# Group norm and a fire block on Trainium2: the squeeze's bias shift as eight small matmuls, the expand weights prepared by three engines

## The chip, the cores and the metric

The kernel runs on one core of a Trainium2 chip. The time is device time in microseconds (us) from one execution of the whole program; each execution computes everything once. Engines are named as in the profile: PE is TensorE's matmul, PEld its weight load (beside PE), DVE is VectorE, ACT ScalarE, POOL GpSimd, SP SyncE, which here only starts DMAs. Each engine runs its own list of instructions in order, and they meet in semaphores.

## The reference

x has 32 images of 512 channels and 56x56 pixels, in float32. It is normalised in 32 groups of 16 channels (no scale, no offset), goes through a fire block, and the result is added to x:

```python
def _gn(v, G=32, eps=1e-5):
    B_, C_, H_, W_ = v.shape
    g = v.reshape(B_, G, C_ // G, H_, W_)
    m = jnp.mean(g, axis=(2, 3, 4), keepdims=True)
    s = jnp.var(g, axis=(2, 3, 4), keepdims=True)
    return ((g - m) / jnp.sqrt(s + eps)).reshape(v.shape)

def _L0_conv_ref(x, squeeze_w, squeeze_b, expand1x1_w, expand1x1_b, expand3x3_w, expand3x3_b):
    s = jax.nn.relu(jnp.einsum('oc,nchw->nohw', squeeze_w, x) + squeeze_b[None, :, None, None])
    e1 = jax.nn.relu(jnp.einsum('oc,nchw->nohw', expand1x1_w, s) + expand1x1_b[None, :, None, None])
    e3 = jax.lax.conv_general_dilated(s, expand3x3_w, window_strides=(1, 1), padding=((1, 1), (1, 1)), dimension_numbers=('NCHW', 'OIHW', 'NCHW'))
    e3 = jax.nn.relu(e3 + expand3x3_b[None, :, None, None])
    return jnp.concatenate([e1, e3], axis=1)

x = x + _L0_conv_ref(_gn(x), ...)
```

The squeeze makes 64 channels of 512, each expand makes 256 of 64.

## The kernel before

**The norm goes into the squeeze.** The image itself is never normalised. The squeeze's weights `wsq_raw` (128 partitions, 4 chunks of channels, 64 outputs) are multiplied by each channel's 1/std to give `wsq`, and what the mean takes away is a shift of the squeeze's bias, the sum over channels of `wsq` times the mean. For an image: DVE takes statistics of 392-pixel pieces (L625) and joins them (L630); PE averages over a group with a 128x128 matrix, `averager` (L271); DVE takes the spread of the channels' means (L644 to L647); PE averages it too (L275); DVE, ACT (square root, L408) and DVE again make 1/std (L652 to L660) and `wsq` (L662). Then DVE multiplies `wsq` by the means (`shift_parts`, L667) and adds over the four chunks (`shift_terms`, L669), PE sums over partitions with two matmuls against a column of ones, one for each half of the output partitions (L280), and DVE subtracts the result from the bias (L675). The counter `norm_step` numbers these steps, 14 an image.

**The halves.** An image is handled as an upper and a lower half of 28 rows. The squeeze (L263) puts the upper half's 64 channels on partitions 0 to 63 and the lower half's on 64 to 127, a quarter of a half at a time, in four groups of 8 matmuls. ACT unloads each (L419, and L424 for the row at the border) to `rows`. PE's third group waits for the first to be unloaded, since there are two banks.

**The expands.** Each number is split into a rounded part (high) and the rest (low), for rows, planes and weights, and three products of them are summed. The 3x3 works on planes that are sums and differences of rows (SUM, DIFF, UPPER, LOWER): DVE makes them of two inputs each (L685, L686, L689), ACT rounds them (`p_high`, L431), DVE takes the rest (`p_low`, L696). PE multiplies them into the banks `shared`, `even` and `odd` (L295), and the 1x1's tiles into the same banks (L316). DVE adds even (L726) and odd (L733) results into `stage` and sets the banks free, ACT adds bias and relu (L459; L451 for the 1x1), and POOL adds x (L557, L549).

**The order of the work** is written out by hand in each engine's `period`, one period an image: while image i is in its expands, the statistics and the norm of image i + 1 run beside it, and PE makes image i + 1's squeeze ahead of image i's last quarter. In the first period DVE has five more chunks of statistics than in a later one (20 pieces, between `combine(i, 1, 1)` and `low(i, 1, 0)`), because nothing had taken them before.

**Ahead of the first period** the expands' weights are prepared. They land in the buffer of image 1, in places that the last three loads of image 1 need later; SP holds these back until `weights_ready`. POOL alone forms the plane weights (two sums, a difference, two halvings and a negation), rounds them and takes the rest (L593 to L611), and PE waits for `weights_ready` ahead of its first expand.

Of the kernel before, what the change touches and what calls it, by code (L numbers as in the profile page):

```python
# [12 lines left out]
P = 128  # L13
EPS = 1e-5
# [5 lines left out]
NORM_STEPS = 14  # L20
# [5 lines left out]
def fire_kernel(nc, x, squeeze_w, squeeze_b, expand1_w, expand3_w, expand_b, group_mean, out):  # L26
# [36 lines left out]
    with ExitStack() as ctx:  # L63
# [29 lines left out]
        shift_parts = sb("shift_parts", [P, KC, S])  # L93
        shift_terms = sb("shift_terms", [P, S])
        ones = sb("ones", [P, 1])
# [54 lines left out]
        ones_set = sem("ones_set")  # L150
        borders_zeroed = sem("borders_zeroed")
        weights_step = sem("weights_step")
# [49 lines left out]
        both_sum = w_stage[:, 7, BC:BC + KS * E]  # L202

# [3 lines left out]
        def _(sp):  # L207
# [17 lines left out]
            sp.wait_ge(weights_ready, 1)  # L225
# [29 lines left out]
        def _(pe):  # L255
# [17 lines left out]
            def group_spread(i):  # L273
                pe.wait_ge(norm_step, i * NORM_STEPS + 4)
# [122 lines left out]
            pe.wait_ge(ones_set, 1)  # L397
# [3 lines left out]
            pe.wait_ge(weights_ready, 1)  # L401
# [3 lines left out]
        def _(act):  # L405
            def root(i):
                act.wait_ge(norm_step, i * NORM_STEPS + 5)
                act.activation(std[:, :], variance, ACT.Sqrt).then_inc(std_done, 1)  # L408
# [120 lines left out]
            act.wait_ge(consts_landed, 5 * 16)  # L529
            act.wait_ge(borders_zeroed, 1)  # L530
# [8 lines left out]
        def _(pool):  # L539
# [49 lines left out]
            pool.memset(ones[:, :], 1.0).then_inc(ones_set, 1)  # L589

            above, centre, below = (w3_raw[:, dy, :] for dy in range(KS))
# [4 lines left out]
            pool.wait_ge(weights_step, 1)  # L596
            pool.tensor_tensor(both_sum, outer_sum, centre, ALU.add).then_inc(weights_step, 1)
            pool.wait_ge(weights_step, 2)
            pool.tensor_tensor(outer_sum, outer_sum, centre, ALU.subtract).then_inc(weights_step, 1)
            pool.wait_ge(weights_step, 3)  # L600
            pool.tensor_scalar(both_sum, both_sum, 0.5, None, ALU.mult)
            pool.tensor_scalar(outer_sum, outer_sum, 0.5, None, ALU.mult)
            pool.tensor_scalar(below, below, -1.0, None, ALU.mult).then_inc(weights_step, 1)
            pool.wait_ge(weights_step, 4)
            for n, src in ((SUM, both_sum), (DIFF, outer_sum), (LOWER, below)):
                last = pool.tensor_copy(w3_high[:, n, :], src)
            last.then_inc(weights_step, 1)
            pool.wait_ge(weights_step, 5)
            pool.tensor_tensor(w1_low[:, :], w1_raw, w1_high[:, :].bitcast(F32), ALU.subtract)
            for n, src in ((SUM, both_sum), (DIFF, outer_sum), (UPPER, above), (LOWER, below)):  # L610
                last = pool.tensor_tensor(w3_low[:, n, :], src, w3_high[:, n, :].bitcast(F32), ALU.subtract)  # L611
            last.then_inc(weights_ready, 1)
# [5 lines left out]
        def _(dve):  # L618
# [22 lines left out]
            def norm_means(i):  # L641
# [4 lines left out]
                step(i, 3, dve.tensor_scalar(inner_var[:, :], mean_ps[:, :, 1], EPS, None, ALU.add), True)  # L646
# [191 lines left out]
```

## Time and profile before

| | us |
|---|---|
| median of 3 runs | 1553.33 |
| lowest, highest | 1551.79, 1556.25 |
| the profiled execution, its own time | 1555.28 |
| its span, first to last instruction | 1553.5 |
| mean granted clock of TensorE, as a share of 2.4 GHz | 0.99 |

The profiled execution took 1.8 us more than its span, and 2.0 us more than the median. All readings below are from its trace, in us from the span's start; a busy share of an engine is a mean over all 32 images and the start, so single stretches are read instead. The clock that a row of the windows view shows is a share of 2.4 GHz: 0.50 is the lower level, 1.2 GHz.

### The profile page before, as it was taken

The page shows a single profiled execution, that of the slowest core. Times are in us where ns is not written, and L with a number is a line of the kernel's source. Part 1 is how long each engine was busy: PE and PEld are TensorE (multiplying, and loading weights), DVE is VectorE, ACT ScalarE, POOL GpSimd, SP SyncE. Part 2 cuts the span into 40 slices and gives each one's busy share as a digit, 9 for nine tenths or more (in the row PEclk, how much of TensorE's full clock was granted, in tenths as well). Part 3 has the DMA queues.
Part 4 walks back from the last instruction along what each step waited for, and adds up shares of the span by engine and source line. Part 5 has one row for each costly group of instructions (what it writes and reads, how often), then busy time and mean ns, then how long its engine had stood idle before and what let it go on. Part 6 is the DMA issues. An engine that isn't in the chain of part 4 may idle for free.

```text
span 1553.5 us, 37527 instructions
## 1 busy us (share of the span) xinstructions
PE 1484.7 (96%) x14208; PEld 1239.2 (80%) x14208; DVE 1262.9 (81%) x2304; ACT 813.4 (52%) x1057; POOL 1150.4 (74%) x603
## 2 busy tenths in 40 slices
PE   3599999999999999999999999999999999999997
PEld 1588789888889888888877889777788887888886
DVE  5888888888888888887888888888888888878853
ACT  0355555555555555555555555554555554545554
POOL 4777887777787777886677887577877776877777
PEclk9799999999999999999999999999999999999999
DMA  8288877787867788877788877688777788767734
GB/s 308 97 286 303 280 255 276 272 288 292 299 235 278 270 288 294 296 253 264 265 285 301 293 256 277 236 291 311 266 270 275 266 296 292 279 220 268 282 144 179
DMA packets 140613, 415.05 MB, mean 267 GB/s; under 512 B 8592, under 2 KB 8976, under 8 KB 140432
## 3 DMA queue, kind: packets, MB, share of 16 engines
q1 hardware_dynamic: 70800, 207.05, 39.5%
q10 hardware_dynamic: 69632, 205.54, 34.5%
q8 instruction: 120, 1.97, 0.5%
q14 instruction: 61, 0.50, 0.1%
HBM read 207.03 MB, written 205.52 MB: 266 GB/s over the span
## 4 chain that ended last, share of the span: by engine, by line
PE 86%; DVE 6%; POOL 3%; issue 2%; DMA 1%; SPq 1%; ACT 1%; POOLq 0%; DVEq 0%; ACTq 0%
PE odd L295 23%; PE squeeze L263 21%; PE even L295 20%; PE shared L295 13%; PE shared L316 4%; PE even L316 2%; PE odd L316 1%; DVE shift_terms L669 1%; DMA image<-expand_w_dram 1%; POOL stage L557 1%; DVE shift_parts L667 1%; DVE wsq L662 1%; PE squeeze L275 1%; PE squeeze L271 1%; POOL w_low L611 1%
## 5 line engine op out<-in xcount | busy, mean ns | idle before, releaser
L557 POOL TENSOR_TENSOR stage<-stage,image 128x784 f32<-128x784 f32 x256 | 513.0, 2004 | 293.8 <-ACT stage L459 293.8
L625 DVE BATCH_NORM_STATS2 pieces<-image 128x6 f32<-128x392 f32 x1024 | 496.2, 552 | 27.1 <-DMA image<-x_dram 25.6
L549 POOL TENSOR_TENSOR image<-e_kept,image 128x784 f32<-128x784 f32 x256 | 499.3, 1964 | 6.0 <-ACT e_kept L451 5.9
L459 ACT ACTIVATE stage<-stage,e_bias 128x784 f32<-128x784 f32 x256 | 243.1, 950 | 218.1 <-DVE stage L726 141.0
L263 PE MATMUL squeeze<-image,wsq 128*64 128x392 f32 x2048 | 346.2, 496 | 0.0
L263 PEld LDWEIGHTS squeeze<-image,wsq 128*64 128x64 f32 x2048 | 145.8, 138 | 179.5 <-issue 179.5
L295 PE MATMUL odd<-p_high,w_high 64*128 64x398 f32 x1536 | 275.0, 346 | 1.0 <-DVE stage L733 1.0
L295 PE MATMUL odd<-p_low,w_high 64*128 64x398 f32 x1536 | 270.9, 340 | 0.0
L295 PE MATMUL odd<-p_high,w_low 64*128 64x398 f32 x1536 | 270.6, 340 | 0.0
L451 ACT ACTIVATE e_kept<-shared,e_bias 128x784 f32<-128x784 f32 x160 | 146.6, 916 | 191.0 <-PE shared L316 165.8
L696 DVE TENSOR_TENSOR p_low<-planes,p_high 128x784 fp32r<-128x784 f32 x128 | 154.8, 1210 | 67.1 <-ACT p_high L431 65.8
L295 PE MATMUL even<-p_high,w_low 64*128 64x398 f32 x1152 | 206.4, 343 | 0.0
L295 PE MATMUL even<-p_low,w_high 64*128 64x398 f32 x1152 | 205.8, 342 | 0.0
L295 PE MATMUL even<-p_high,w_high 64*128 64x398 f32 x1152 | 205.3, 341 | 0.0
L542 POOL TENSOR_TENSOR s_low<-rows,s_high 128x784 fp32r<-128x784 f32 x64 | 120.5, 1882 | 75.8 <-ACT s_high L439 75.8
L295 PEld LDWEIGHTS odd<-p_high,w_high 64*128 64x128 f32 x1536 | 151.5, 185 | 12.0 <-DVE stage L733 7.1
L295 PE MATMUL shared<-p_high,w_high 64*128 64x398 f32 x768 | 140.4, 353 | 17.2 <-POOL w_low L611 15.2
L295 PEld LDWEIGHTS odd<-p_low,w_high 64*128 64x128 f32 x1536 | 150.7, 184 | 0.0
L295 PEld LDWEIGHTS odd<-p_high,w_low 64*128 64x128 f32 x1536 | 150.6, 184 | 0.0
L419 ACT ACTIVATE rows<-squeeze,sq_bias 128x392 f32<-128x392 f32 x128 | 75.3, 588 | 141.8 <-PE squeeze L263 141.8
L295 PE MATMUL shared<-p_high,w_low 64*128 64x398 f32 x768 | 135.9, 338 | 4.4 <-issue 4.4
L431 ACT ACTIVATE p_high<-planes 128x784 fp32r<-128x784 f32 x128 | 106.1, 856 | 59.0 <-DVE planes L686 55.1
(82 smaller groups left out, 2182.0 us busy)
## 6 DMA issues: line engine op xcount, KB each, us to landing
image<-x_dram SPq DMA_DIRECT2D x256, 784.0 KB, 7.2
out_dram<-image ACTq DMA_DIRECT2D x128, 784.0 KB, 5.7
out_dram<-stage ACTq DMA_DIRECT2D x128, 784.0 KB, 4.8
image<-expand_w_dram SPq DMA_DIRECT2D x2, 576.0 KB, 11.9
wsq_raw<-squeeze_w_dram SPq DMA_DIRECT2D x1, 128.0 KB, 13.1
image<-expand_w_dram SPq DMA_DIRECT2D x2, 64.0 KB, 12.9
averager<-group_mean_dram SPq DMA_DIRECT2D x1, 64.0 KB, 10.2
sq_bias_raw<-squeeze_b_dram SPq DMA_DIRECT2D x2, 0.2 KB, 10.0
```

The lines of the kernel that those rows point to most:

```text
L263: last = pe.matmul(bank[h * S:(h + 1) * S, 0:QC], wsq[:, k, :], images[b][:, k, h, q * QC:(q + 1) * QC], start=k == 0, stop=k == KC - 1)
L295: last = pe.matmul(banks[:, h, 0:RUN], w[half], layout[half, begin:begin + RUN], start=start and step == 0, stop=stop and step == len(todo ...
L316: last = pe.matmul(banks[:, h, 0:QC], w[half], layout[half, begin:begin + QC], start=step == 0, stop=step == len(todo) - 1)
L419: last = act.activation(rows[:, q * QROWS + 1:(q + 1) * QROWS + 1, :], src, ACT.Relu, bias=sq_bias[:, :])
L431: act.activation(plane_rows(p_high[g], group), planes[:, 2 * group:2 * group + 2, :, :].rearrange("p n r c -> p (n r) c"), ACT.Identity).t ...
L451: act.activation(e1_kept[j % 2][:, :, :], e1_banks(j)[:, :, 0:QC], ACT.Relu, bias=e_bias[:, c:c + 1]).then_inc(e1_relu, 1)
L459: act.activation(rows_of, rows_of, ACT.Relu, bias=e_bias[:, chunk:chunk + 1]).then_inc(e3_relu, 1)
L542: pool.tensor_tensor(s_low[g][:, :], band_rows(g), s_high[g][:, :].bitcast(F32), ALU.subtract).then_inc(s_low_done, 1)
L549: pool.tensor_tensor(res, e1_kept[j % 2][:, :, :], res, ALU.add).then_inc(e1_out, 1)
L557: pool.tensor_tensor(rows_of, rows_of, x_rows, ALU.add).then_inc(e3_out, 1)
L625: dve.bn_stats(pieces[:, k, 2 * q + h, :], images[b][:, k, h, q * QC:(q + 1) * QC]).then_inc(pieces_done, 1)
L696: dve.tensor_tensor(plane_rows(p_low[g], group), planes[:, 2 * group:2 * group + 2, :, :].rearrange("p n r c -> p (n r) c"), plane_rows(p_ ...
```

## The change

**The bias shift.** The four group means are copied from PSUM to an SBUF tile by one more DVE instruction (L640 of the changed kernel), DVE's product and its sum go, and PE multiplies each chunk of `wsq` by its column of means, four chunks by two halves, accumulating. An image has 13 steps in place of 14, and the square root and the spread matmul wait for numbers one higher. **The weights.** POOL only makes the two sums and the difference. ACT rounds all five weight tensors, with the factor (1, -1, 0.5, 0.5) in the same instruction, between its first square root and its first unload. DVE takes the rest, with the factor in one `scalar_tensor_tensor`, between the bias and its first `combine`. `weights_ready` counts to 5.

```diff
-NORM_STEPS = 14
+NORM_STEPS = 13
...
+        W3_FROM = [(UPPER, above, 1.0), (LOWER, below, -1.0), (SUM, both_sum, 0.5), (DIFF, outer_sum, 0.5)]
...
             def bias_shift(i):
-                pe.wait_ge(norm_step, i * NORM_STEPS + 13)
-                for h in range(HALVES):
-                    last = pe.matmul(shift_ps[h * S:(h + 1) * S], shift_terms[:, :], ones[:, :], start=True, stop=True)
+                pe.wait_ge(norm_step, i * NORM_STEPS + 12)
+                for k in range(KC):
+                    for h in range(HALVES):
+                        last = pe.matmul(shift_ps[h * S:(h + 1) * S], wsq[:, k, :], group_means_sb[:, k:k + 1],
+                                         start=k == 0, stop=k == KC - 1)
                 last.then_inc(shift_done, 1)
...
             root(0)
             act.wait_ge(consts_landed, 5 * 16)
+            act.wait_ge(weights_landed, 4 * 16)
+            act.activation(w1_high[:, :], w1_raw, ACT.Identity).then_inc(weights_high, 1)
+            for n, src, factor in W3_FROM:
+                if n == SUM:
+                    act.wait_ge(weights_summed, 2)
+                if n == DIFF:
+                    act.wait_ge(weights_summed, 3)
+                act.activation(w3_high[:, n, :], src, ACT.Identity, scale=factor).then_inc(weights_high, 1)
             act.wait_ge(borders_zeroed, 1)
...
             pool.wait_ge(weights_landed, 4 * 16)
-            pool.tensor_copy(w1_high[:, :], w1_raw)
-            pool.tensor_copy(w3_high[:, UPPER, :], above)
-            pool.tensor_tensor(outer_sum, above, below, ALU.add).then_inc(weights_step, 1)
...
+            pool.tensor_tensor(outer_sum, above, below, ALU.add).then_inc(weights_summed, 1)
+            pool.wait_ge(weights_summed, 1)
+            pool.tensor_tensor(both_sum, outer_sum, centre, ALU.add).then_inc(weights_summed, 1)
+            pool.wait_ge(weights_summed, 2)
+            pool.tensor_tensor(outer_sum, outer_sum, centre, ALU.subtract).then_inc(weights_summed, 1)
...
-                step(i, 3, dve.tensor_scalar(inner_var[:, :], mean_ps[:, :, 1], EPS, None, ALU.add), True)
-                step(i, 4, dve.tensor_tensor(off_square[:, :], off_mean[:, :], off_mean_ps, ALU.mult))
+                step(i, 3, dve.tensor_scalar(inner_var[:, :], mean_ps[:, :, 1], EPS, None, ALU.add))
+                step(i, 4, dve.tensor_copy(group_means_sb[:, :], mean_ps[:, :, 0]), True)
+                step(i, 5, dve.tensor_tensor(off_square[:, :], off_mean[:, :], off_mean_ps, ALU.mult))
...
-            def norm_shift(i):
-                wait(dve, shift_done, i)
-                step(i, 12, dve.tensor_tensor(shift_parts[:, :, :], wsq[:, :, :],
-                                              mean_ps[:, :, 0:1].broadcast_to([P, KC, S]), ALU.mult), True)
-                step(i, 13, dve.tensor_reduce(shift_terms[:, :], shift_parts[:, :, :].rearrange("p k o -> p o k"),
-                                              AXIS.X, ALU.add))
...
             norm_weights(0)
-            norm_shift(0)
             norm_bias(0)
+            dve.wait_ge(weights_high, 1)
+            dve.tensor_tensor(w1_low[:, :], w1_raw, w1_high[:, :].bitcast(F32), ALU.subtract).then_inc(weights_ready, 1)
+            for turn, (n, src, factor) in enumerate(W3_FROM):
+                dve.wait_ge(weights_high, turn + 2)
+                dve.scalar_tensor_tensor(w3_low[:, n, :], src, factor, w3_high[:, n, :].bitcast(F32),
+                                         ALU.mult, ALU.subtract).then_inc(weights_ready, 1)
             combine(0, 0, 0)
```

On PE, at the end of an image's 1x1 tiles, ahead of the next image's squeeze, before the change:

```order
L316 MATMUL shared<-s_high,w_high 128x392 x2
L316 MATMUL shared<-s_low,w_high 128x392 x2
L316 MATMUL shared<-s_high,w_low 128x392 x2
L280 MATMUL squeeze<-ones,shift_terms 64x1 x2
L263 MATMUL squeeze<-image,wsq 64x392 x32
```

and with it:

```order
L319 MATMUL shared<-s_high,w_high 128x392 x2
L319 MATMUL shared<-s_low,w_high 128x392 x2
L319 MATMUL shared<-s_high,w_low 128x392 x2
L282 MATMUL squeeze<-group_means,wsq 64x1 x8
L264 MATMUL squeeze<-image,wsq 64x392 x32
```

Eight matmuls of one column stand where two stood; the rest of the row is as it was.

On ACT, ahead of the first period, before the change (square root, then the four unloads of the first squeeze):

```order
L408 ACTIVATE std<-squeeze 128x4 [waits norm_step]
L419 ACTIVATE rows<-squeeze,sq_bias 128x392 [waits norm_step,squeeze_done,borders_zeroed,consts_landed]
L424 ACTIVATE rows<-squeeze,sq_bias 64x56
L419 ACTIVATE rows<-squeeze,sq_bias 128x392 [waits squeeze_done]
L424 ACTIVATE rows<-squeeze,sq_bias 64x56
```

and with it:

```order
L410 ACTIVATE std<-squeeze 128x4 [waits norm_step]
L533 ACTIVATE w_high<-image 128x256 [waits weights_landed,consts_landed]
L539 ACTIVATE w_high<-image 128x768 x2
L539 ACTIVATE w_high<-image 128x768 [waits weights_summed] x2
L421 ACTIVATE rows<-squeeze,sq_bias 128x392 [waits squeeze_done,norm_step,borders_zeroed]
L426 ACTIVATE rows<-squeeze,sq_bias 64x56
L421 ACTIVATE rows<-squeeze,sq_bias 128x392 [waits squeeze_done]
```

The first unload now stands behind five roundings, two of which wait for POOL.

## Rows read from the trace of the kernel before

**Rows 1.** The page: busy time by engine, and shares of the chain that ended last.

```profile
PE 1484.7 (96%) x14208; PEld 1239.2 (80%) x14208; DVE 1262.9 (81%) x2304; ACT 813.4 (52%) x1057; POOL 1150.4 (74%) x603
PE 86%; DVE 6%; POOL 3%; issue 2%; DMA 1%; SPq 1%; ACT 1%; POOLq 0%; DVEq 0%; ACTq 0%
```

**Rows 2.** Waits: who for whom, us in total, times, longest.

```profile
PEld squeeze L280 <- DVE shift_terms L669: 16.9, 31, 1.0
...
PE shared L295 <- POOL w_low L611: 15.2, 1, 15.2
...
PEld squeeze L271 <- issue: 8.2, 31, 0.3
PEld squeeze L275 <- issue: 7.9, 31, 0.3
```

**Rows 3.** Timeline of POOL, the start: start, us, instruction.

```profile
28.57 0.40 POOL L593 CAST w_high<-image 128x256 fp32r<-128x256 f32 x1 [22.10 <-DMA image<-expand_w_dram]
...
29.78 1.81 POOL L595 TENSOR_TENSOR image<-image 128x768 f32<-128x768 f32 x1
...
47.01 9.27 POOL L611 TENSOR_TENSOR w_low<-image,w_high 128x768 fp32r<-128x768 f32 x4
```

**Rows 4.** Timeline of PE, the start of the program.

```profile
27.66 13.45 PE L263 MATMUL squeeze<-image,wsq 128*64 128x392 f32 x64
56.33 0.70 PE L295 MATMUL shared<-p_high,w_high 64*128 64x398 f32 x2 [15.22 <-POOL w_low L611]
...
67.53 0.42 PE L316 MATMUL even<-s_high,w_high 64*128 64x392 f32 x2
...
69.24 0.45 PE L295 MATMUL shared<-p_high,w_high 64*128 64x398 f32 x2 [0.94 <-DVE p_low L696]
```

**Rows 5.** Timeline of DVE, the start.

```profile
41.77 0.57 DVE L685 TENSOR_TENSOR planes<-rows 128x392 f32<-128x392 f32 x1 [13.75 <-ACT rows L419]
...
43.36 1.59 DVE L689 TENSOR_TENSOR planes<-rows 128x784 f32<-128x784 f32 x1
44.88 3.00 DVE L696 TENSOR_TENSOR p_low<-planes,p_high 128x784 fp32r<-128x784 f32 x2
47.80 2.16 DVE L685 TENSOR_TENSOR planes<-rows 128x392 f32<-128x392 f32 x1
...
54.50 7.58 DVE L625 BATCH_NORM_STATS2 pieces<-image 128x6 f32<-128x392 f32 x16
...
66.39 0.96 DVE L726 TENSOR_TENSOR stage<-even,diff 128x784 f32<-128x784 f32 x1
```

**Rows 6.** Timeline of ACT, the start.

```profile
35.88 0.59 ACT L419 ACTIVATE rows<-squeeze,sq_bias 128x392 f32<-128x392 f32 x1 [1.70 <-PE squeeze L263]
36.48 0.30 ACT L424 ACTIVATE rows<-squeeze,sq_bias 64x56 f32<-64x56 f32 x1
...
43.48 0.86 ACT L431 ACTIVATE p_high<-planes 128x784 fp32r<-128x784 f32 x1 [0.99 <-DVE planes L686]
...
68.25 0.89 ACT L451 ACTIVATE e_kept<-shared,e_bias 128x784 f32<-128x784 f32 x1
```

**Rows 7.** The chain that ended last, an image in mid-run: start, us, what.

```profile
737.40 0.43 DVE wsq L662
...
737.85 0.43 DVE shift_parts L667
...
738.31 0.61 DVE shift_terms L669
```

**Rows 8.** Timeline of PE's weight loads around that image's shift.

```profile
738.96 0.20 PEld L280 LDWEIGHTS squeeze<-ones,shift_terms 128*64 128x64 f32 x4 [0.97 <-DVE shift_terms L669]
739.07 0.14 PEld L263 LDWEIGHTS squeeze<-image,wsq 128*64 128x64 f32 x2
```

**Rows 9.** Source view of L280, its matmuls: duration in ns, min/median/max.

```profile
L280 PE MATMUL squeeze<-ones,shift_terms x128: 197/217/264, 27.5 to 1488.9; 128*64 128x1 f32 x128
```

**Rows 10.** Windows: busy time of each engine, then PEclk, DMA share, GB/s.

```profile
43.30:56.30 13.00, 0.00 (x0) 0.00 (x0) 13.00 (x11) 1.71 (x2) 12.91 (x8) 0.50 0.00 1
56.30:60.40 4.10, 4.07 (x24) 4.06 (x26) 4.10 (x10) 0.67 (x1) 1.79 (x1) 0.50 0.64 206
...
992.20:995.70 3.50, 3.50 (x22) 3.50 (x24) 0.03 (x1) 1.64 (x3) 1.74 (x1) 0.51 0.16 21
...
1367.80:1374.60 6.80, 6.13 (x38) 6.16 (x40) 3.67 (x5) 3.96 (x5) 5.85 (x3) 0.50 0.16 21
```

**Rows 11.** The chain that ended last, around 990: start, us, what.

```profile
990.30 1.87 issue
```

More of the change, by code:

```diff
@@ L92, in fire_kernel @@
         wsq = sb("wsq", [P, KC, S])
-        shift_parts = sb("shift_parts", [P, KC, S])
-        shift_terms = sb("shift_terms", [P, S])
-        ones = sb("ones", [P, 1])
+        group_means_sb = sb("group_means", [P, KC])
         averager = sb("averager", [P, P])
@@ L149, in fire_kernel @@
         consts_landed = sem("consts_landed")
-        ones_set = sem("ones_set")
         borders_zeroed = sem("borders_zeroed")
-        weights_step = sem("weights_step")
+        weights_summed = sem("weights_summed")
+        weights_high = sem("weights_high")
         weights_ready = sem("weights_ready")
@@ L202, in fire_kernel @@
         both_sum = w_stage[:, 7, BC:BC + KS * E]
+        above, centre, below = (w3_raw[:, dy, :] for dy in range(KS))
+        W3_FROM = [(UPPER, above, 1.0), (LOWER, below, -1.0), (SUM, both_sum, 0.5), (DIFF, outer_sum, 0.5)]
         block = ctx.enter_context(nc.Block())
@@ L588, in _ @@
             pool.memset(rows[:, HROWS + 1, :], 0.0).then_inc(borders_zeroed, 1)
-            pool.memset(ones[:, :], 1.0).then_inc(ones_set, 1)
-            above, centre, below = (w3_raw[:, dy, :] for dy in range(KS))
             pool.wait_ge(weights_landed, 4 * 16)
-            pool.tensor_copy(w1_high[:, :], w1_raw)
-            pool.tensor_copy(w3_high[:, UPPER, :], above)
-            pool.tensor_tensor(outer_sum, above, below, ALU.add).then_inc(weights_step, 1)
[L596 to L612, printed above, removed]
+            pool.tensor_tensor(outer_sum, above, below, ALU.add).then_inc(weights_summed, 1)
[3 more added lines that the diff above has]
+            pool.tensor_tensor(outer_sum, outer_sum, centre, ALU.subtract).then_inc(weights_summed, 1)
             s_split_low(0, 0)
@@ L649, in norm_variance @@
+                step(i, 5, dve.tensor_tensor(off_square[:, :], off_mean[:, :], off_mean_ps, ALU.mult))
             def norm_variance(i):
                 dve.wait_ge(spread_done, i + 1)
-                dve.wait_ge(norm_step, i * NORM_STEPS + 4)
-                step(i, 5, dve.tensor_tensor(variance, inner_var[:, :], spread_ps, ALU.add), True)
+                dve.wait_ge(norm_step, i * NORM_STEPS + 5)
+                step(i, 6, dve.tensor_tensor(variance, inner_var[:, :], spread_ps, ALU.add), True)
@@ L661, in norm_weights @@
[L661 to L670 removed]
+                step(i, 7, dve.reciprocal(r0[:, :], std[:, :]), True)
@@ new lines, in norm_weights @@
+                step(i, 8, dve.tensor_tensor(r0_part, r0[:, :], variance, ALU.mult), True)
+                step(i, 9, dve.tensor_tensor(r0_miss, r0[:, :], r0_part, ALU.mult), True)
+                step(i, 10, dve.tensor_scalar(r0_fix, r0_miss, -0.5, 1.5, ALU.mult, ALU.add), True)
+                step(i, 11, dve.tensor_tensor(rstd[:, :, 0], r0[:, :], r0_fix, ALU.mult), True)
+                wait(dve, squeeze_done, i * QUARTERS)
+                step(i, 12, dve.tensor_tensor(wsq[:, :, :], wsq_raw[:, :, :], rstd.broadcast_to([P, KC, S]), ALU.mult))
```

19 lines of the change are left out of this document (5 added, 14 removed).

## The prediction, made blind

> **What bounds the kernel now.** I read the page first: PE is busy for 1484.7 of 1553.5 us and holds 86% of the chain that ended last [rows 1]. So only two things can move the time: work added to PE or taken from it, and idle time of PE. The waits view says where the idle time is. One wait is long, 15.2 us ahead of the first expand, for POOL's last weight tensor; and one is short but comes with each of the 31 later images, ahead of the shift matmuls, where the weight loads stand idle for 16.9 us in all [rows 2]. The change goes at both. For each I ask what is late next.
>
> Differences under 0.3% (4.7 us) can hardly be told from no change here.
>
> **The shift in images 1 to 31: the gain.** The 16.9 us are not all wait. Ahead of L271 and L275, where nothing is waited for, the weight loads also stand idle, 8.2 and 7.9 us in 31 times, 0.26 us each [rows 2]: that is what it costs PE to pass from the expands to the small matmuls. 16.9 - 8.1 = 8.8 us are wait. Does it go entirely? In the image shown, `wsq` is done at 737.83, and DVE's two instructions behind it take until 738.92; the shift's loads start at 738.96 after 0.97 us of idle time, so without a wait they would start at 738.96 - 0.97 + 0.26 = 738.25 [rows 7, 8]. `wsq` is 0.4 us ahead of that, so the whole wait goes. The copy of the means comes earlier, behind L646, in DVE's slack ahead of PE's spread matmul; an operation of four columns, it stands outside the part of the chain that follows that matmul. Cost: nothing; were it on the path, some 0.2 us an image, which the 0.4 us still cover.
>
> **The shift: the cost.** Two source matmuls (each recorded as two passes) occupy PE's loads from 738.96 to 739.07, when the squeeze's first load starts: 0.055 us a matmul [rows 8]. Six more are 0.33 us an image, 31 x 0.33 = 10.3 us. Below this I see no reason to go: the loads are of 64 columns as before. Above it there is one, priced as a rival. Net over the images: **8.8 - 10.3 = -1.5 us, a loss**. Releasing DVE 1.06 us earlier brings nothing: it then waits for the shift before L675, and nothing that PE needs stands there.
>
> **The start: when the weights are ready.** They land at 28.57 [rows 3]. POOL has three sums left, 1.81 us each with DVE idle, but 9.27 / 4 = 2.32 with DVE busy beside it [rows 3]. DVE's new low parts run beside them, so I take 2.32 plus 0.06 between: done at 28.57 + 7.1 = 35.7. ACT's last rounding takes 0.86 (as `p_high`, about the same size [rows 6]): 36.6. DVE's last low part, about 1 us: 37.6, against 56.3. So the weights are ready before the squeeze is unloaded, PE no longer waits for them, and SP's last three loads of image 1 go out 19 us earlier, long before DVE wants them.
>
> **The start: what ACT's detour costs.** PE's third squeeze group waits for the first unload. That group began at about 35.8 (the second unload starts at 35.88, when the second group is done [rows 6]). Now the first unload starts behind ACT's last rounding, at 36.6, and takes 0.59 + 0.30 [rows 6]: 37.5. The squeeze thus ends 1.7 us later, at 42.8 in place of 41.1 [rows 4].
>
> **The start: what is late next.** PE's first expand needs the first planes, then PE works for 67.53 - 56.33 = 11.2 us (with 4.1 us of it at the clock's lower level [rows 10]) until it needs bank `even`, which DVE frees with L726 [rows 4]. DVE: from 41.77 + 1.7 = 43.5, two L685/L686 of about 0.5, L689 1.6 (POOL's `s_low` beside it, as in the row), to 46.0; two low parts 1.1 and 1.0 (three us for two in the row with POOL busy throughout, 0.9 each for those with it idle): the first is out at 47.1, which starts PE, the second at 48.1. Three plane instructions in 1.9, 50.0; twenty pieces of statistics at 7.58 / 16 = 0.47 us, 59.5; a low part and the add, 1.9: **61.4, against 67.35** [rows 5]. PE, started at 47.1 instead of 56.3, is there at 58.3. So of the 9.2 us that PE's start moves, 3.1 are lost again to DVE. Behind L726, ACT's relu and unload of a 1x1 tile come before PE's next plane, the one at 69.24 [rows 4, 6]; that order stays, so the plane moves by the same **5.9 us**, to 63.3.
>
> Its bounds: with POOL at 1.81, ACT barely late (0.2 us), and DVE's planes undisturbed, 43.5 becomes 42.0, L689 and the low parts 0.9, and the add ends at 58.9: 8.5 us. If POOL's and DVE's instructions ran strictly in turn, POOL would need 5.6 + 2.3 = 7.9 us, 0.8 more than I took: 5.1 us.
>
> Two-input DVE instructions beside POOL do stretch: L685 took 0.57 at 41.77 and 2.16 at 47.80 [rows 5]. The Trainium skill (SBUF — State Buffer, "Who interferes with whom") says that a DVE instruction with two SBUF inputs and a GpSimd instruction that reads SBUF exclude each other; by that rule the lower bound, 5.1, would stand in the sum for 5.9. The trace agrees in kind, while POOL's 2.32 is less than a full turn for each.
>
> **The start: the clock.** PE will now stand idle about 3.1 us for `even`, work 0.5, and stand 1.3 more. In the trace the clock fell after idle stretches: it was at 0.50 through the idle 43.3 to 56.3 and stayed there for PE's first 4.1 us; at 0.51 for 3.5 us after PE had stood idle for 1.87 us, put down to issue, ahead of 992.2; at 0.50 for 6.8 us from 1367.8 on [rows 10, 11]. From 63.3 PE has no slack until the squeeze, so half speed costs directly: 1.7 us for 3.5 us, 3.4 for 6.8. Before, PE idled only 0.94 there [rows 4]. I take **-1.7**, with ends 0 and -3.4.
>
> **Sum**: 5.9 - 1.7 - 1.5 = 2.7 us gained. On the span 1553.5 that is 1550.8; the profiled run was 2.0 us above the median, so I take the gain from the median: 1553.3 - 2.7 = **1550.6**. Ends: 8.5 - 1.5 = 7.0 and 5.1 - 3.4 - 1.5 = 0.2, so 1546.3 to 1553.1.
>
> **Rivals.**
> *The start goes smoothly.* The clock holds its upper level through the two short idle stretches, and POOL, ACT and DVE hardly disturb each other: 5.9 to 8.5 less 1.5, 1546.3 to 1548.9; I write 1547.5. For it: the work of 0.5 us lies between them; against it: a single idle stretch of 1.87 us was enough at 990 [rows 11], and here there are two.
> *The shift matmuls don't overlap (slower).* The third matmul goes to the same half of the array's columns as the first. If its load had to wait until the first is through, each pair would cost a matmul's 0.217 us [rows 9]: four pairs 0.87 us, 0.76 more than now; less the wait of 0.28 this is 0.48 us an image, 14.8 us in all against 4.2 from the start: 1553.3 + 10.6 = 1563.9. It decides for "slower by 0.3%" from 0.085 us a matmul. Against it: the squeeze's first load, to the same half, starts at 739.07, before the shift's first matmul has ended (738.96 + 0.22) [rows 8, 9].
> The Trainium skill (TensorE: Matmul & The Clock Gate, "LDWEIGHTS") puts a load at its columns divided by 1.2, 53 ns for 64. If the two passes of a matmul were loaded one behind the other, an estimate from that page is 0.107 us a matmul, which would land on this rival; the rows show 0.055 for both together, and that decides.
> *PE's earlier start counts in full.* DVE would have to free `even` by 58.3; its instructions don't fit by 3 us at their present lengths. 9.2 - 1.5: 1545.6.
> *The loads go faster in a row.* Eight equal-sized ones at half of 0.055 would give back 6.8 us in all: 1543.8. No row shows it.
>
> **How the numbers follow.** Forecast 0.55, its own range 1548.7 to 1553.5; smooth start 0.26; no overlap 0.10; full start 0.04; faster loads 0.02; and 0.03 for a start still worse than its bound. The range takes in the forecast and the smooth start, widened by the scatter of the runs (the three lie 4.5 us apart), and leaves out the rest: 1545.8 to 1554.8. Faster than 1548.6: the smooth start, most of it, the two small rivals and a tenth of the forecast, 0.34. Slower than 1558.0: 0.10. The rest, 0.56.
>
> **What would show it.** In the profile after: no wait of PE for weights; PE's first expand near 47; the add of `even` near 61 with PE idle ahead of it; the windows behind it at 0.50 or 1.00 decide between forecast and smooth start. In mid-run: no wait ahead of the shift, and the squeeze's first load 0.44 us behind the shift's first (0.87 by the no-overlap rival), so that images take 0.05 us more than now. Wrong would I be, above all, if DVE's low parts keep POOL's sums from running, if images differ from before by more than 0.1 us, or if another engine is late in the first image.

## The result, and the profile after

| | before | after |
|---|---|---|
| median, us | 1553.08 (4 runs) | 1542.63 (4 runs) |
| lowest, highest | 1551.79, 1556.25 | 1540.89, 1542.98 |
| profiled execution, its own time | 1555.28 | 1542.65 |
| its span | 1553.5 | 1540.8 |

The ratio of the means is 0.9927, with a 95% interval of 0.991 to 0.9945. The medians are 10.4 us apart, where 2.7 were forecast and the fast end of the range was 1545.8. The miss is larger than the gain that was forecast, so the question is where the other 8 us came from. The two profiled executions are 12.7 us apart in span, because before's took 2.2 us more than its median; places read from them add up to that and not to 10.4.

First the places that the prediction spoke of. The start, in the timelines of after, PE first, then DVE, ACT and POOL (start, us, instruction, and in brackets the idle time before it and what ended it):

```profile
36.17 5.51 PE squeeze L264 x32
...
60.91 0.81 PE even L319 x6
61.72 0.93 issue
62.65 3.35 PE shared L298 x18
```

(these four are from the chain that ended last)

```profile
28.65 1.63 DVE L785 TENSOR_TENSOR w_low<-image,w_high 128x256 fp32r<-128x256 f32 x1 [0.44 <-ACT w_high L533]
30.20 6.80 DVE L788 SCALAR_TENSOR_TENSOR w_low<-image,w_high 128x768 fp32r<-128x768 f32 x4
42.32 0.57 DVE L672 TENSOR_TENSOR planes<-rows 128x392 f32<-128x392 f32 x1 [5.32 <-ACT rows L421]
...
43.28 2.61 DVE L676 TENSOR_TENSOR planes<-rows 128x784 f32<-128x784 f32 x1
...
49.55 9.45 DVE L618 BATCH_NORM_STATS2 pieces<-image 128x6 f32<-128x392 f32 x20
...
59.80 0.96 DVE L713 TENSOR_TENSOR stage<-even,diff 128x784 f32<-128x784 f32 x1
```

```profile
34.48 0.84 ACT L539 ACTIVATE w_high<-image 128x768 fp32r<-128x768 f32 x1 [1.65 <-POOL image L605]
35.23 0.57 ACT L421 ACTIVATE rows<-squeeze,sq_bias 128x392 f32<-128x392 f32 x1
```

```profile
28.18 1.82 POOL L601 TENSOR_TENSOR image<-image 128x768 f32<-128x768 f32 x1 [21.75 <-DMA image<-expand_w_dram]
30.08 1.88 POOL L603 TENSOR_TENSOR image<-image 128x768 f32<-128x768 f32 x1
32.03 2.41 POOL L605 TENSOR_TENSOR image<-image 128x768 f32<-128x768 f32 x1
```

The weights are ready at 37.0 (30.20 + 6.80), as against 56.3 [rows 3]. DVE's first add of `even` ends at 60.8, where the prediction had 61.4 and before 67.35 [rows 5]; its block of 20 statistics pieces stands in front of it. PE idles ahead of the 1x1 tile at 60.91 (2.35 us, for DVE's L713) and again ahead of the plane at 62.65, which was at 69.24 [rows 4]. The clock, in the windows view of after (PE, PEld, DVE, ACT and POOL busy, then PEclk, DMA share, GB/s):

```profile
51.60:61.80 10.20, 7.77 (x82) 7.13 (x80) 10.20 (x20) 3.11 (x5) 1.90 (x1) 1.00 0.00 0
61.80:68.60 6.80, 5.95 (x36) 5.98 (x38) 4.48 (x9) 4.07 (x5) 6.77 (x4) 0.50 0.19 76
68.60:72.00 3.40, 3.40 (x40) 3.23 (x38) 3.00 (x4) 0.90 (x2) 2.42 (x2) 0.99 0.37 112
```

It was at the lower level for 6.8 us, the forecast's far end. Now mid-run, PE's weight loads around the shift (timeline of after), to be held against [rows 8]:

```profile
730.68 0.55 PEld L282 LDWEIGHTS squeeze<-group_means,wsq 128*64 128x64 f32 x16 [0.26 <-issue]
731.14 0.20 PEld L264 LDWEIGHTS squeeze<-image,wsq 128*64 128x64 f32 x4
```

The idle time ahead of the shift is 0.26 us, which is also what the passage to the other small matmuls costs [rows 2], and the squeeze's first load follows 0.46 us behind the shift's first (0.44 forecast). So each step holds here. Still, images 2 to 25 did not take the time that was forecast. The starts of an image's first 1x1 tile in the timelines of PE:

| tile of image | before | after | earlier by |
|---|---|---|---|
| 0 | 59.48 | 50.05 | 9.4 |
| 2 | 153.76 | 149.62 | 4.1 |
| 26 | 1272.29 | 1261.25 | 11.0 |
| 31 | 1509.47 | 1496.83 | 12.6 |

An ordinary image became 0.09 us longer (46.18 to 46.27), so over 24 images after should have fallen back, and it gained 6.9 us. The loop's body is six images; its four turns begin with images 2, 8, 14 and 20, and the images behind the loop are unrolled (written out one after the other). A seam is here the place where one turn ends and the next begins, and the time was lost at the three of them. Before, around image 8 (the chain that ended last; "issue" is time in which the engine waited for nothing that the profile shows):

```profile
430.00 1.07 PE shared L295 x10
431.07 1.08 issue
432.15 0.81 PE shared L295 x4
```

PE stops in the middle of a plane, ten matmul records behind its start, and does it again at 712.16 (1.44 us) and 992.17 (1.87 us, which is [rows 11]). After has no such idle time. The waits view of before and then of after, PE for nothing shown, in total, times, longest:

```profile
PE shared L295 <- issue: 5.4, 4, 1.9
```

```profile
PE shared L298 <- issue: 2.0, 2, 1.1
```

One part of the 6.9 us is not in every execution. The clock fell behind the third seam in this trace of before [rows 10]; in that of `before_pad64` (below), which stops at the same three seams (for 1.75, 1.32 and 1.32 us) without such a fall, images 2 to 25 took 1116.6 us, against 1118.5 in before and 1111.6 in after. So the gain there is 5.0 us by one pair of traces and 6.9 by the other.

The last 1.6 us of the table, between images 26 and 31, lie in images 28 and 29. In both kernels ACT stands idle ahead of the same rounding of planes, 3.28 us before and 3.45 us after. Before, PE then waited 2.66 us and the clock was at 0.50 for 6.8 us from 1367.8 [rows 10]. After, PE waited 1.24 us there and 0.88 us an image later, and the clock stayed up:

```profile
1356.00:1363.00 7.00, 6.50 (x72) 6.53 (x74) 5.67 (x7) 5.13 (x7) 5.91 (x4) 1.00 0.22 31
```

Why the same idle time of ACT reached PE in two parts is not shown.

### The profile page after: what moved, and what is told of

It is laid out like the page before. It is cut to its first block, busy times and chain, and to the rows that moved or that the text cites. A ratio compares the mean times of both kernels' runs of the same rounds, so it can differ in the third digit from the quotient of the medians.

```text
span 1540.8 us, 38179 instructions
## 1 busy us (share of the span) xinstructions
PE 1490.6 (97%) x14592; PEld 1247.9 (81%) x14592; DVE 1236.4 (80%) x2277; ACT 816.9 (53%) x1062; POOL 1134.4 (74%) x589
## 4 chain that ended last, share of the span: by engine, by line
PE 91%; POOL 2%; DVE 2%; DMA 2%; issue 1%; SPq 1%; ACT 1%; POOLq 0%; ACTq 0%; DVEq 0%
PE odd L298 26%; PE squeeze L264 21%; PE even L298 19%; PE shared L298 13%; PE shared L319 6%; PE even L319 2%; PE odd L319 1%; PE squeeze L282 1%; POOL stage L567 1%; DMA image<-expand_w_dram 1%; DVE pieces L618 1%; POOL image L559 1%; DMA image<-x_dram 1%; PE squeeze L272 1%; PE squeeze L276 1%
## 5 line engine op out<-in xcount | busy, mean ns | idle before, releaser
L298 PE MATMUL odd<-p_high,w_high 64*128 64x398 f32 x1536 | 269.9, 346 | 0.0
L298 PE MATMUL odd<-p_low,w_high 64*128 64x398 f32 x1536 | 266.3, 341 | 0.0
L298 PE MATMUL odd<-p_high,w_low 64*128 64x398 f32 x1536 | 265.9, 341 | 0.0
L298 PE MATMUL even<-p_high,w_low 64*128 64x398 f32 x1152 | 199.9, 341 | 0.0
L298 PE MATMUL even<-p_low,w_high 64*128 64x398 f32 x1152 | 199.3, 340 | 0.0
L298 PE MATMUL even<-p_high,w_high 64*128 64x398 f32 x1152 | 198.8, 339 | 0.0
L298 PEld LDWEIGHTS odd<-p_high,w_high 64*128 64x128 f32 x1536 | 146.8, 186 | 10.2 <-DVE stage L720 5.3
L298 PEld LDWEIGHTS odd<-p_low,w_high 64*128 64x128 f32 x1536 | 146.0, 185 | 0.0
L298 PEld LDWEIGHTS odd<-p_high,w_low 64*128 64x128 f32 x1536 | 146.0, 184 | 0.0
L298 PE MATMUL shared<-p_low,w_high 64*128 64x398 f32 x768 | 132.9, 340 | 0.0
```

What stands on the lines that cost most here:

```text
L298: last = pe.matmul(banks[:, h, 0:RUN], w[half], layout[half, begin:begin + RUN], start=start and step == 0, stop=stop and step == len(todo ...
```

## The experiments

The theories are three. The idle times at the seams went because six more matmuls an image moved PE's code against the pieces in which it is fetched (F); because DVE's shorter chain and PE's missing wait changed the rhythm (D); or because the whole run is 4.5 us earlier against the stream of DMAs (S). Ratios are to before in the same session, whose median lay between 1553.26 and 1554.34 us. A record is one entry of the trace; a matmul leaves four, two passes of its weight load and two of its own.

**Each half of the change alone, and more PE code without the change.** The kernel with only the shift, `shift_only`, is after with the preparation of the weights as in before:

```diff
-            pool.tensor_tensor(outer_sum, above, below, ALU.add).then_inc(weights_summed, 1)
...
+            pool.tensor_copy(w1_high[:, :], w1_raw)
+            pool.tensor_copy(w3_high[:, UPPER, :], above)
+            pool.tensor_tensor(outer_sum, above, below, ALU.add).then_inc(weights_step, 1)
...
```

> The eight shift matmuls with the weights prepared by POOL alone, as before. After is 12.7 us shorter in span than before, of which only some 4.5 us stand ahead of image 1's shift; the images cost 0.09 us more each, and the rest, about 8.5 us net of other images' 0.09, went because PE no longer stands idle for 1.1 to 1.9 us (put down to issue) early in images 8, 14 and 20, the first of each turn of the loop, with less of it in the unrolled images behind. Theory F (code position): PE's instructions are fetched in pieces from memory, and six more matmuls an image move the seam of the loop against the pieces. Theory D (the chain): the stalls went with DVE's two instructions and PE's wait for them. Theory S (the start): they went because the whole run is some 4.5 us earlier against the stream of DMAs. F and D expect 1553.1 - 8.5 + 2.5 = about 1547 us here and no idle time at the three seams; S expects 1554 to 1556 and the idle times as before.

Measured: 1548.35 us, ratio 0.9965 (0.995 to 0.9979), 1.4 us above what F and D expected. There is no idle time at the three seams. `weights_only` is the reverse, before with the new preparation:

```diff
-            pool.tensor_copy(w1_high[:, :], w1_raw)
...
+            act.activation(w1_high[:, :], w1_raw, ACT.Identity).then_inc(weights_high, 1)
...
+                dve.scalar_tensor_tensor(w3_low[:, n, :], src, factor, w3_high[:, n, :].bitcast(F32),
+                                         ALU.mult, ALU.subtract).then_inc(weights_ready, 1)
```

> The kernel before with only the preparation of the weights spread over POOL, ACT and DVE. F and D: the gain of the start alone, 4.5 us (5.9 to 6.6 at DVE's first add of even, less the clock's lower level behind it), so about 1548.6 us, with 1.1 to 1.9 us of idle time at images 8, 14 and 20 as before. S: 1540 us and no idle time there.

Measured: 1551.09 us, ratio 0.9982 (0.997 to 0.9994). The idle times stay; the chain of `weights_only` at image 8:

```profile
423.92 1.07 PE shared L300 x10
424.99 1.38 issue
426.38 0.81 PE shared L300 x5
```

It is 5.8 us earlier than before's and at the same tenth record of the plane, so the earlier start does not remove it: S falls. The gain, 2.2 us, is less than the 4.5 expected. Its trace has an idle stretch of DVE of 3.92 us in image 26 (below) that before doesn't have, with the clock at 0.50 for 6.8 us behind it; but that execution, 1547.88 us, was the fastest of ten, so the trace alone doesn't account for the median. The two halves together give 7.1 us of the 10.4. `repeated` is before with the same two shift matmuls made four times:

```diff
-                for h in range(HALVES):
-                    last = pe.matmul(shift_ps[h * S:(h + 1) * S], shift_terms[:, :], ones[:, :], start=True, stop=True)
+                for again in range(KC):
+                    for h in range(HALVES):
+                        last = pe.matmul(shift_ps[h * S:(h + 1) * S], shift_terms[:, :], ones[:, :],
+                                         start=True, stop=True)
```

> The kernel before with its two shift matmuls made four times over, so that PE has the same number of instructions as in after, and DVE's two instructions and PE's wait for them stay. Cost of six more matmuls: 31 x 0.35 = 10.9 us. F: the idle times at images 8, 14 and 20 go, so 1553.1 + 10.9 - 8.5 to 10 = 1554 to 1555.5 us. D and S: they stay, about 1564 us.

Measured: 1557.98 us, ratio 1.0027 (1.0016 to 1.0038). DVE's chain is untouched, six useless matmuls an image should cost 10.9 us, and 4.7 are seen (1553.26 to 1557.98). The waits view of `repeated`:

```profile
PE shared L297 <- issue: 1.1, 1, 1.1
```

The idle times at the seams are gone: D falls, since nothing of DVE's changed. The total is 2.5 us above the upper end of what F expected: less came back than F's sum had, 6.2 us in place of 8.5 to 10.

**The place alone.** Six matmuls an image change the length of the loop as well as its place. These kernels are before with n one-column matmuls behind the first squeeze, where PE stands idle 15 us for the weights [rows 2]; they write to a bank that nothing reads, and the loop itself is unchanged. In all four, image 2's first 1x1 tile stands at 153.5 to 154.7 us, within 0.9 us of before's 153.76, so the padding moved the start by little. With n = 18, `before_pad18`:

```diff
                 squeeze(0, 0, n)
+            for again in range(18):
+                pe.matmul(even_banks[0:S, 0, 0:1], shift_terms[:, :], ones[:, :], start=True, stop=True)
             pe.wait_ge(weights_ready, 1)
```

> The kernel before with 18 one-column matmuls (72 records of PE and its loads, 18 x 64 bytes x 4 = 4.5 KB of code, as many as after has more ahead of its loop) behind the first squeeze, where PE stands idle 15 us for the weights, so that they cost nothing by themselves; they write to a bank that nothing reads. Nothing else is changed. Theory P: what counts is where the loop lies against the 16 KB pieces in which PE's code is fetched, so the idle times at images 8, 14 and 20 go or change by much: 1546 to 1549 us. Theory L: what counts is the length of an image's code (24 records more in after and in the run with repeated matmuls), so all stays: 1553 us, with 1.1 to 1.9 us of idle time at the three images.

Measured: 1546.77 us, ratio 0.9947 (0.9928 to 0.9967): 18 useless matmuls ahead of the loop make before 7.6 us faster (1554.34 in that session), and the three idle times are gone. Its waits view has two left, both behind the loop:

```profile
PE shared L295 <- issue: 1.9, 2, 1.1
```

n = 32 and n = 46:

> The same with 32 matmuls (128 records, 8 KB, half a piece). P: the idle times at the three images go or change; L: as before.

> The same with 46 matmuls (184 records, 11.5 KB). P: the idle times at the three images differ from those of 18 and 32 in at least one of the three kernels; L: as before in all.

Measured: 1558.97 us with 32, ratio 1.0024 (1.0013 to 1.0036), and 1550.64 us with 46, ratio 0.9979 (0.9966 to 0.9992). With 32 the chain at image 8 reads:

```profile
427.90 2.35 PE odd L295 x26
430.26 2.95 issue
433.20 3.20 PE shared L295 x18
```

The idle time is now longer and stands ahead of the plane, not in it, with 2.52 and 2.94 us at the other two seams, and the clock was at 0.50 for 3.4 us behind two of them. With 46 it is 1.59, 1.26 and 1.47 us. The same work thus takes from 1546.8 to 1559.0 us by the place of its loop. `before_pad64` adds 256 records, a whole piece:

```diff
-            for again in range(18):
+            for again in range(64):
```

> The kernel before with 64 one-column matmuls behind the first squeeze: 256 records, 16 KB, a whole piece if a record is an instruction of 64 bytes. The loop then lies as in before. Theory P (the place within a 16 KB piece counts): idle time of 1.1 to 1.9 us at images 8, 14 and 20, at the same instruction as before (the tenth record of the image's first plane), about 1553 us. If it counts how much code there is in all, or something else that the padding does, the idle times are elsewhere or gone, as with 18, 32 and 46.

Measured: 1553.37 us, ratio 0.9999 (0.9987 to 1.001). Its timeline of PE at image 8:

```profile
430.56 0.33 PE L295 MATMUL shared<-p_high,w_low 64*128 64x398 f32 x1
432.65 0.45 PE L295 MATMUL shared<-p_high,w_low 64*128 64x398 f32 x1 [1.75 <-issue]
```

and that of before:

```profile
430.74 0.33 PE L295 MATMUL shared<-p_high,w_low 64*128 64x398 f32 x1
432.15 0.45 PE L295 MATMUL shared<-p_high,w_low 64*128 64x398 f32 x1 [1.08 <-issue]
```

PE stops between the same two matmuls. 18, 32 and 46 change the stop, 64 restores it: what counts repeats every 256 records, and the page of before says what a piece is (queue, kind, packets, MB, share):

```profile
q8 instruction: 120, 1.97, 0.5%
q14 instruction: 61, 0.50, 0.1%
```

1.97 MB in 120 packets are 16 KB each, 256 instructions of 64 bytes if each record is one. In the list of packets those of q8 come 9 to 17 us apart, 13 in the mean, the time in which PE passes 256 of the 888 records of an image's 46.2 us; so q8 is most likely PE's. One of them also lies close ahead of each seam. In before, in a window of 1.5 us around the stop at image 8 (--dma, window 429.5:431):

```profile
q8 instruction: 1, 0.02, 4.0%
```

It was on its way from 429.81 to 430.78, and PE went on at 432.15. In before, `weights_only` and the padded forms with 32, 46 and 64, PE goes on at all fifteen stops 1.2 to 2.1 us after such a packet has landed. The Trainium skill ("Runtime: NRT & Kernel Launch", section "Instruction fetch mechanics") says the same of the pieces: code comes in blocks of 16 KiB, ahead of execution as long as it is sequential, and a taken branch whose target isn't among the pages held forces a fetch before execution goes on. The runs agree in part: a packet comes at each seam, where the loop branches back, and costs 1.1 to 3.0 us of idle time a seam in these five kernels; but it comes in `after`, `shift_only`, `repeated` and `before_pad18` too, and there no idle time over 0.3 us is seen. How much of the fetch shows depends on where the loop lies.

**After is at a lucky place.** `after_pad46` is after with 46 such matmuls:

```diff
                 squeeze(0, 0, n)
+            for again in range(46):
+                pe.matmul(even_banks[0:S, 0, 0:1], wsq[:, 0, :], group_means_sb[:, 0:1], start=True, stop=True)
             pe.wait_ge(weights_ready, 1 + PLANES)
```

> After with 46 such matmuls behind the first squeeze, in its idle 5.3 us: 184 records, which with the 72 that it has more than before makes 256, a whole piece, so that its loop starts at the place in a piece where before's starts. P: idle time of 1 to 2 us comes back at images 8, 14 and 20, so 1547 to 1550 us if the start of the loop is what counts; L: no idle time there, 1542.6 us.

Measured: 1560.61 us, ratio to before 1.0047 (1.0031 to 1.0064), 18 us above after and 10.6 above the upper end of what P gave. The waits view:

```profile
PE shared L298 <- issue: 11.3, 7, 2.8
```

Each seam now has two idle times (2.45 and 0.92 us at image 8, 1.99 and 0.41, 2.81 and 1.71), and the granted clock was at 0.50 for 6.8 us at each of the three. So the idle time comes back, but more than before's at what was meant to be the same start of the loop. Its body is longer than before's, so its end lies elsewhere: that the end of the loop counts too is a possible reason, and no run isolates it.

**The same on ACT.** In before and after, and in all kernels above but `weights_only`, ACT stands idle once, for 3.3 to 4.2 us, ahead of the same rounding of planes in the unrolled images, put down to issue. `after_actpad` puts 64 fulfilled waits at the head of ACT's list:

```diff
+            for again in range(64):
+                act.wait_ge(borders_zeroed, 1)
             root(0)
```

> After with 64 waits that are already fulfilled at the head of ACT's list (4 KB if each is an instruction), where ACT is idle; PE's code is as in after. In after (and in all runs so far) ACT stands idle for 3.3 to 3.5 us, put down to issue, ahead of a rounding of planes in image 28, which costs PE 1.2 to 2.7 us. If that too is code that comes late, it moves, shrinks or goes: 1539 to 1544 us; if it belongs to that place in the work, it stays at 3.3 to 3.5 us and the time at 1542.6.

Measured: 1542.09 us, ratio to before 0.9925 (0.9902 to 0.9948). The timeline of ACT in after, and in this kernel:

```profile
1349.39 0.86 ACT L433 ACTIVATE p_high<-planes 128x784 fp32r<-128x784 f32 x1 [3.45 <-issue]
```

```profile
1325.01 0.92 ACT L453 ACTIVATE e_kept<-shared,e_bias 128x784 f32<-128x784 f32 x1 [3.86 <-issue]
```

The idle time moved to another instruction and didn't shrink. So it belongs to a place in ACT's list and not to the work; the total does not tell (1542.63 to 1542.09, two runs of the second).

**What is late in the first image.** `spread_stats` spreads DVE's five extra chunks over the first period:

```diff
                 if first:
-                    for g, c in ((0, 2), (0, 0), (0, 3), (0, 1), (1, 2)):
+                    for g, c in ((0, 2), (0, 0)):
                         statistics(1, 1, g, c)
...
+                if first:
+                    statistics(1, 1, 0, 3)
...
```

> After, with the five extra chunks of statistics of the first period not in one block ahead of DVE's first add of even, but two there, and one behind each of low(0,1,1), the first add of odd and the second add of even. If that block is what PE waits for at 58.5 to 62.6 in after (2.35 us ahead of the 1x1 tile, 0.93 ahead of the plane), those two idle times go and the clock, at half speed from 61.8 to 68.7 in after, stays up: up to 3.3 + 2.7 us less, but DVE is then late for later adds by 1 to 3 us. I expect 1538 to 1541 us. If PE waited for something else, 1542.6.

Measured: 1542.40 us (1540.04 to 1545.41), ratio to before 0.9929 (0.9907 to 0.995): no different from after, and outside the 1538 to 1541 expected. The two idle times went, and three came, in its timeline of PE:

```profile
61.96 0.45 PE L298 MATMUL odd<-p_high,w_high 64*128 64x398 f32 x2 [0.68 <-DVE stage L720]
...
67.47 0.45 PE L298 MATMUL odd<-p_high,w_high 64*128 64x398 f32 x2 [1.44 <-DVE stage L700]
...
73.11 0.45 PE L298 MATMUL odd<-p_high,w_high 64*128 64x398 f32 x2 [1.59 <-DVE stage L720]
```

That is 3.7 us against 3.3, so DVE's work in that period was still waited for, only later. But the clock stayed up in this trace (1.00 from 56 to 76 us), and image 2's tile came at 148.04, 1.6 us earlier than after's. Near 937 us the trace loses 1.7 us again: PE waits 1.48 us for DVE, whose statistics had waited 1.81 us for a load of x. The new order thus gained at the start about what this execution lost there, and four runs do not tell whether it gains in all. `early_stats` takes two chunks out of it, into DVE's idle 5.3 us before the first planes:

```diff
                 if first:
-                    for g, c in ((0, 2), (0, 0), (0, 3), (0, 1), (1, 2)):
+                    for g, c in ((0, 3), (0, 1), (1, 2)):
...
+            for g, c in ((0, 0), (0, 2)):
+                statistics(1, 1, g, c)
             combine(0, 0, 0)
```

> After, with two of the five extra chunks of statistics of image 1 put into DVE's idle 5.3 us between the last low part of the weights (37.0) and the first planes (42.3), where the chunks have landed. If DVE's block of statistics is what PE waits for in the first image: DVE's first add of even ends at 57.0 in place of 60.8, PE is not idle at 58.5 (2.35 us) nor ahead of the next plane (0.93 us), and the clock stays up where it fell at 61.8 (some 2 us), so 1537.5 to 1540 us. If the clock falls all the same: 1539.5 to 1541. If the start's order doesn't matter: 1542.6 us.

Measured: **1536.98 us**, ratio to before 0.9894 (0.9875 to 0.9913), the lowest median of the study, from five runs of which three took 1535.4 to 1537.0 and two 1540.7 and 1540.8. The profiled execution is one of the last two (1540.66). In its windows:

```profile
54.20:62.00 7.80, 7.80 (x90) 7.78 (x88) 7.80 (x15) 4.45 (x7) 3.44 (x2) 1.00 0.00 0
62.00:70.00 8.00, 8.00 (x90) 7.59 (x87) 7.77 (x14) 4.32 (x6) 8.00 (x6) 1.00 0.46 182
```

PE is busy throughout and the clock stays at its upper level. Only in part is that because DVE was earlier: its first add of `even` ended at 59.4, where 57.0 was expected and after had 60.8. In this execution PE also came 2.35 us later (49.28, against 46.93), since the clock had fallen at 37.1 during the first squeeze, which took 7.21 us in place of 5.51. Image 1's squeeze still began 3.5 us earlier than in after (79.41, against 82.92). No trace shows one of the other three. Last, `old_shift_best`: the same with the old shift, and with the 18 padding matmuls that took its seams away.

```diff
-                pe.wait_ge(norm_step, i * NORM_STEPS + 12)
-                for k in range(KC):
...
+                pe.wait_ge(norm_step, i * NORM_STEPS + 13)
...
+            for again in range(18):
+                pe.matmul(even_banks[0:S, 0, 0:1], shift_terms[:, :], ones[:, :], start=True, stop=True)
```

> Everything that helped, without the eight shift matmuls: the kernel before with the weights prepared by three engines, the 18 padding matmuls ahead of the loop (which took the idle time at images 8, 14 and 20 away), and two chunks of statistics taken early. It stands against the run with early statistics, which has the new shift. Theory 1: the new shift by itself costs PE 0.09 us in an ordinary image (46.27 against 46.18) and its gain lay only in moving PE's code, so this kernel is 31 x 0.09 = 2.8 us faster, less about 1 us for the wait of 0.97 that one image in six had before: 1535 us. Theory 2: DVE's shorter chain is worth something beyond PE's wait: 1537 us or more.

Measured: 1538.15 us, ratio to before 0.9901 (0.9885 to 0.9918). The total is not told apart from `early_stats`, and it misses Theory 1's 1535 and falls where Theory 2 had it. The traces say more: from image 2's tile to image 26's it took 1111.99 us (145.41 to 1257.40), against 1112.68 (146.15 to 1258.83) with the new shift. Each has one idle stretch of its own in there, 1.12 us of PE ahead of 1257.27 in this kernel and 0.49 ahead of 193.06 in the other. Without them it is 1110.9 against 1112.2, which would put the new shift at 1.3 us in 24 images, 0.05 us each (0.9 us, if all of the 0.9 us by which that one image of `early_stats` was longer is left out). A second pair of traces without idle time at the seams has less: `before_pad18` took 1112.3 us over the same images, or 1111.5 without an idle stretch of 0.84 us of its own, against 1111.6 in after, 0.1 us. What `old_shift_best` had won it lost in image 26, in the chain:

```profile
1269.11 0.05 DVEq L709
1269.15 3.88 issue
1273.03 0.10 DVE stage L710
```

This is an idle stretch of DVE as in `weights_only`, whose DVE list has the same order of instructions in the loop. PE waited 3.71 us for it, and the image took 53.0 us in place of 46.2. In `early_stats` the same image took 47.7 us. So what hides Theory 1 in the total is, by these traces, this stop, and not a worth of DVE's shorter chain beyond PE's wait. With the new shift DVE's longest such stretch is 2.4 to 2.6 us at another instruction, and in `shift_only` there is none. Whether padding on DVE would move it was not tried.

## Why the prediction was wrong

The forecast's sum had three terms, 5.9 for the start, -1.7 for the clock and -1.5 for the images. It had a silent fourth, that everything else stays.

- **The wait ahead of the shift goes entirely**: right for the loop. 0.26 us are left, and `wsq` is ready in time. In one unrolled image PE waits 1.24 us for `wsq` (at 1287.91), behind an idle stretch of DVE of 2.42 us.
- **The shift costs 0.055 us a matmul, a net loss in the images**: right in the cost, 0.46 us for eight, with ordinary images 0.09 us longer. The net loss is 0.1 us in 24 images by one pair of traces without idle time at the seams (`before_pad18` and after) and 1.3 by the other (`old_shift_best` and `early_stats`), where 1.5 was forecast for 31. The slower rival, no overlap, did not occur.
- **Ready weights near 37, first add of `even` near 61, DVE late next**: right; 37.0 and 60.8, against 37.6 and 61.4. The rule that POOL and two-input DVE instructions take turns was weighed as the lower bound: POOL's third sum was stretched to 2.41 us and its first two, 1.82 and 1.88, hardly, so the three took 6.3 us with the gaps between them where 7.1 were forecast. DVE paid instead, 1.63 us for 256 columns, and 2.61 us for the planes beside POOL's `s_low`. The 1.59 us of before's row [rows 5], which the prediction took to stand beside `s_low`, stood beside POOL's copy of a weight tensor (L606). The two errors nearly cancel: PE's first expand came at 46.93, forecast near 47.1.
- **The start 5.9, the clock -1.7**: both too small. The plane was 6.6 us earlier; the clock fell, and for 6.8 us, the far end. 4.1 us were left at image 2, so the clock and what follows cost 2.5. That the start as a whole gave 4.1 us, as against 4.2 forecast, is in part luck: the two misses cancel.
- **"Sum: 5.9 - 1.7 - 1.5"**: this is the step that failed. It took over before's span with its seams in it. The term that was left out, PE's idle times at images 8, 14 and 20 and the lower clock behind the third, came to 6.9 us between images 2 and 26 of the traced executions, net of what the images cost, and to 5.0 against `before_pad64`, in which the clock didn't fall. The prediction read one of these rows [rows 11], as evidence on the clock, and widened the range for "the scatter of the runs", but gave no price to the change moving PE's code, 24 records an image and 72 ahead of the loop. `before_pad18` shows the price apart: 6.2 us over the same images, with no part of the change in it.
- The list of rivals had none by which PE's code could be better placed, or worse. `before_pad32` and `after_pad46` show that the other side was as open: padding alone made a kernel 7.6 us faster to 18 us slower.

The change is thus worth about as much as forecast where it acts, plus 5 to 7 us for where it put the loop. `before_pad18` has no idle time at the seams either, and after is 4.1 us faster (1546.77 to 1542.63), with 4.7 us at image 2 in the traces. The two were measured in different sessions, and the intervals of their ratios to before touch (0.9928 to 0.9967, and 0.991 to 0.9945).

What stays open: whether it is the start or the end of the loop in a piece that decides; why ACT's idle time in image 28 cost PE less with the change; and whether padding on DVE and ACT could remove the idle stretches of the unrolled images.

## What to carry to other kernels

Before summing up a change, list the idle times put down to issue that come at the same instruction of each turn of a loop. Here they belonged to the place of the code, and any edit that adds or removes instructions on that engine, ahead of the loop or in it, may take or bring them. Give them a rival of their own, and compare kernels with a padded twin that has none. Where a first period has more work than the others, count the idle time of the engine in the prologue before changing the order within the period.

## What the runs showed of the hardware

- 18 to 64 small matmuls in an idle place ahead of a loop moved the time of unchanged work between 1546.8 and 1559.0 us; with a whole piece of 256 records it was the same as without (ratio 0.9999).
- Idle time at a seam cost twice where the clock fell behind it: in the trace of `after_pad46` 10.3 us of idle time at the seams went with 20.5 us at the lower level, and the three images took 20.2 us more than ordinary ones. That execution was 3.3 us above the kernel's median.
- In the unrolled code behind the loop ACT stood idle 3.3 to 4.2 us and DVE up to 4.6 us in one stretch, longer than any single stop of PE at a seam (2.95 us). ACT's moved to another instruction with 64 waits at the head of its list; that it too is code that comes late is argued from that, not shown.
